# Two weighted passes of a graph network: the adjacency of two tiles kept in memory between them, dense products dealt out over chunks

## The chip, the cores and the metric

The kernel runs on one core of one Trainium2 chip. The metric is the device time of one execution in microseconds (us); the number that counts is the median of several runs.

## The reference

Four graph layers act one after the other on 6250 nodes with 128 features, over one list of 106,250 edges that is sorted by destination. Each layer is `x = x + layer(relu(layernorm(x)))`. The change touches only the fourth, a two-step graph convolution:

```
def gcn_conv(x, src, dst, ew, W, b, n):
    h = x @ W
    deg = jax.ops.segment_sum(ew, dst, num_segments=n)
    dinv = jnp.where(deg > 0, jax.lax.rsqrt(deg), 0.0)
    norm = dinv[src] * ew * dinv[dst]
    out = jax.ops.segment_sum(h[src] * norm[:, None], dst, num_segments=n)
    return out + b

def features(z):
    z = prelu(gcn_conv(z, src, dst, ew, W0, b0, n), prelu_w)
    z = prelu(gcn_conv(z, src, dst, ew, W1, b1, n), prelu_w)
    return z
```

Both steps sum rows over the same edges with the same weights `ew`; only the rows differ. In the kernel the sum of a step comes first and the product with W behind it, and the factors `dinv` are multiplied into the rows and the results.

## The kernel before, in words

The edges are padded to 106,496: 104 chunks of 8 tiles of 128 edges. Nodes lie in 49 blocks of 128, features on the partitions of `acc` [128, 6400], which collects the sums transposed. Four passes go over all chunks: n = 1 (attention), 2 (unweighted, with degrees), 3 and 4 (the two weighted steps above). Passes 3 and 4 run the same code with other tables. In front of them stands the first layer, a loop of its own with scatters.

In passes 3 and 4 ("mixed") a chunk's 8 tiles are done in two ways.

Six tiles are gathered ("thin"). SP loads the chunk's source indices into `idx` (L550), POOL issues one indirect gather of 128 rows per tile (L618) into one of four row buffers `G`, DVE writes a weighted one-hot `S` of the local destination per tile (L1644), and TensorE (PE) multiplies rows by one-hots, summing six tiles in one PSUM bank (L1103). DVE adds the bank to a window of 128 columns of `acc` (L1656).

Two tiles (`DENSE = 2`) are not gathered ("dense"). The destinations of one tile span at most 12 nodes (`SLOTS`). DVE writes two one-hots, of the low part of the source times the weight (L1631, 128 columns) and of source block and slot together (L1633, 600 columns). PE multiplies them (L1092, two halves of 300 columns, in PSUM `psA` and `psB`), which gives that tile's weighted adjacency, [128 low sources, 50 blocks x 12 slots]. ACT copies it into `dense` in SBUF (L878). After a turn of 8 chunks (`TURN`, 16 dense tiles, 192 columns per block) PE runs `dense_sums` in one go: 49 products, one per block, of the staged rows with 192 columns of adjacency, summed in `psC` (L1113). DVE then adds 12 columns per tile to `acc` during the next turn (L1667, 16 adds), and reads the node where each add begins from SBUF into a register first (L438).

The order on each engine is written out by hand: a turn is an unrolled loop body of 8 chunks, the first turn apart from the loop (`all_turns`), and engines meet by counting semaphores. Waits that matter here: POOL starts the gathers of chunk c when the sums of chunk c - 4 are done (the row buffer is free) and its indices have landed; SP loads the indices of chunk c when the rows of chunk c - 4 have landed; PE needs `made`, the one-hots, the rows and, for its bank, the add of two chunks before; DVE at chunk c adds the sums of chunk c - 1.

Between passes 3 and 4 a short stage multiplies by W0, applies bias and prelu, and writes table 4 to memory (L477), from which pass 4 gathers.

Of the kernel before, what the change touches and what calls it, by code (L numbers as in the profile page):

```python
# [31 lines left out]
P = 128  # L32
D = 128
# [10 lines left out]
DENSE = 2  # L44
TURN = 8
# [15 lines left out]
class Spot:  # L61
# [3 lines left out]
    def __init__(self, i, k):  # L65
        self.c = i * TURN + k
        self.r, self.use, self.k = k % ROWS, i * (TURN // ROWS) + k // ROWS, k % 2
        self.first = isinstance(i, int) and i == 0
        self.thin = bass.ds(self.c * TILES + DENSE, TILES - DENSE)

    def column(self, t):
        return bass.ds(self.c * TILES + t, 1)

# [8 lines left out]
def build_program(nc, a, out):  # L82
# [19 lines left out]
    NS = TURN * DENSE * SLOTS  # L102
    THIN = TILES - DENSE
# [5 lines left out]

    sums_dram = [nc.dram_tensor(f"sums_{q}", [ACC, D], F32, kind="Internal").ap() for q in range(SUMS)]  # L110

    with ExitStack() as ctx:
# [15 lines left out]
        arena = sb("arena", max(ACC, 6 * CHUNK) + 5 * CHUNK)  # L128
        top = arena[:, 0:max(ACC, 6 * CHUNK)]
# [13 lines left out]
        big = [arena[:, max(ACC, 6 * CHUNK) + k * CHUNK:max(ACC, 6 * CHUNK) + (k + 1) * CHUNK] for k in range(5)]  # L143
        dense = arena[:, 0:HIS * NS]
# [12 lines left out]
        attr = [sb(f"attr{k}", CHUNK, rows=RB1)[:, :] for k in range(2)]  # L157
# [23 lines left out]
        top_old = sb("top_old", P)  # L181
        top_diag = sb("top_diag", P)
# [10 lines left out]
        keyhots = [early[:, 2 * P + k * KEYS:2 * P + (k + 1) * KEYS] for k in range(2)]  # L193
        key = sb("key", E_COLS)
# [20 lines left out]
        lohot = sb("lohot", TILES * P, BF16)  # L215
        hihot = sb("hihot", TILES * BLOCKS, BF16)
        zeros = lohot[:, :].bitcast(F32)[:, 0:ACC // 16]
# [65 lines left out]
        mixed = sems("mixed", "made counted kept applied spread")  # L283

# [48 lines left out]

        def tiles_before(n):

            return (n - 3) * CHUNKS * DENSE
# [99 lines left out]
        def first_node(eng, c, t=0):  # L436

            return eng.value_load(dst_i[0:1, bass.ds(c * TILES + t, 1)], min_val=0, max_val=N - 1)  # L438
# [6 lines left out]
        def dense_at(col):  # L445

            return dense.rearrange("p (b h s) -> p b h s", b=2, s=NS)[:, :, :, col:col + SLOTS]
# [13 lines left out]
        def _(sp):  # L461
# [78 lines left out]
            def load_thin_indices(n):  # L540
                before = (n - 3) * (CHUNKS // ROWS)

                def turn(i):
                    for k in range(TURN):
                        at = Spot(i, k)
                        if n == 3 and at.first and k < ROWS:
                            sp.wait_ge(rows_in[at.r], 16 * TILES * 2 * TURNS)
                        else:
                            sp.wait_ge(mrows[at.r], 16 * THIN * (at.use + before))
                        sp.dma_start(idx[at.r][:, DENSE:TILES], a["src"][:, at.thin]).then_inc(midx[at.r], 16)  # L550
                return turn

            write_table(2)
            walk(sp, general, lw[2]["added"], [(load_indices(2), 0)], [load_indices(2)], [], 0)
            for n in (3, 4):
# [3 lines left out]
                with sp.Else():  # L559
                    all_turns(sp, load_thin_indices(n))  # L560
            for j in range(NJ):
# [10 lines left out]
        def _(pool):  # L572
# [33 lines left out]
            def thin_gathers(n):  # L606
                before = (n - 3) * (CHUNKS // ROWS)

                def turn(i):
                    for k in range(TURN):  # L610
# [4 lines left out]
                        pool.wait_ge(midx[at.r], 16 * (at.use + (before + 1)))  # L615
                        pool.sem_inc(turns, 1)
                        for t in range(DENSE, TILES):
# [63 lines left out]
        def _(act):  # L681
# [187 lines left out]
            def dense_kept(n):  # L869
                m = mixed  # L870

                def turn(i):
                    for k in range(TURN):
                        at = Spot(i, k)
                        for t in range(DENSE):
                            col = (k * DENSE + t) * SLOTS
                            act.wait_ge(m["counted"], at.c * DENSE + (t + 1 + tiles_before(n)))
                            A.copy(dense_at(col), counts_in((k * DENSE + t) % 2)).then_inc(m["kept"], 1)  # L878
                return turn

            def mixed_act(n):
                with act.If(general > 0):
                    pass
                with act.Else():
                    act.wait_ge(begun, n + 1)
                    all_turns(act, dense_kept(n))

# [16 lines left out]
        def _(pe):  # L904
# [175 lines left out]
            def mixed_turn(n):  # L1080
                m, s = mixed, lw[n]
                before = (n - 3) * (CHUNKS // ROWS)

                def dense_counts(at, k):

                    for t in range(DENSE):
                        b = (k * DENSE + t) % 2
                        pe.wait_ge(m["made"], at.c * DENSE + (t + 1 + tiles_before(n)))
                        if not (at.first and k * DENSE + t < 2):
                            pe.wait_ge(m["kept"], at.c * DENSE + (t - 1 + tiles_before(n)))  # L1090
                        for q in range(2):
                            ins = M.matmul((psA, psB)[b][:, q * 512:q * 512 + KEYS // 2], lohots[b],  # L1092
                                           keyhots[b][:, q * (KEYS // 2):(q + 1) * (KEYS // 2)], start=True, stop=True)
                        ins.then_inc(m["counted"], 1)

                def gathered_sums(at, k):

                    pe.wait_ge(s["onehot"], at.c + 1)
                    pe.wait_ge(mrows[at.r], 16 * THIN * (at.use + (before + 1)))
                    if not (at.first and k < 2):  # L1100
                        pe.wait_ge(s["added"], at.c - 1)
                    for t in range(DENSE, TILES):
                        ins = M.matmul((psD, psE)[at.k][:, 0:P], G[at.r][:, t * D:(t + 1) * D],  # L1103
                                       S[at.k][:, t * P:(t + 1) * P], start=(t == DENSE), stop=(t == TILES - 1))
                    ins.then_inc(s["sums"], 1)

                def dense_sums(i):

                    pe.wait_ge(m["kept"], (i + 1) * (TURN * DENSE) + tiles_before(n))
                    if not isinstance(i, int):  # L1110
# [713 lines left out]
```

## Time and profile before

| what | us |
|---|---|
| median of 3 runs (lowest to highest) | 5870.86 (5865.54 to 5871.86) |
| the profiled execution's own time | 5865.18 |
| its span, first to last instruction | 5862.7 |
| mean granted TensorE clock, share of full speed | 0.817 |
| busy: PE / PE weight loads / DVE / ACT / POOL | 4027 / 3409 / 3057 / 1530 / 4056 |

In the span, the first layer fills roughly the first 1700 us, the attention pass 1850 to 2910, pass 2 2970 to 4030, pass 3 4112 to 4935, and pass 4 4988 to 5812. A busy share over the whole span mixes these stages; a change inside passes 3 and 4 is read from their own stretch. In the rows further down, PE is the stream of matrix products and PEld that of weight loads, which overlap. One float32 product is two instructions on each, so 49 products show as 98. Where a line says "issue" as the releaser, the profile shows nothing that the engine waited for.

### The profile page before, as it was taken

The page shows a single profiled execution, that of the slowest core. Times are in us where ns is not written, and L with a number is a line of the kernel's source. Part 1 is how long each engine was busy: PE and PEld are TensorE (multiplying, and loading weights), DVE is VectorE, ACT ScalarE, POOL GpSimd, SP SyncE. Part 2 cuts the span into 40 slices and gives each one's busy share as a digit, 9 for nine tenths or more (in the row PEclk, how much of TensorE's full clock was granted, in tenths as well). Part 3 has the DMA queues.
Part 4 walks back from the last instruction along what each step waited for, and adds up shares of the span by engine and source line. Part 5 has one row for each costly group of instructions (what it writes and reads, how often), then busy time and mean ns, then how long its engine had stood idle before and what let it go on. Part 6 is the DMA issues. An engine that isn't in the chain of part 4 may idle for free.

```text
span 5862.7 us, 91689 instructions
## 1 busy us (share of the span) xinstructions
PE 4027.3 (69%) x23985; PEld 3408.7 (58%) x23985; DVE 3056.9 (52%) x9727; ACT 1529.7 (26%) x3323; POOL 4056.4 (69%) x3756
## 2 busy tenths in 40 slices
PE   3767777767754888888735555554777876777776
PEld 2655555555543777777724444443566665666665
DVE  3655555555526888888831111113455555455455
ACT  3444444444423444444310000001111111111111
POOL 0888888888852777777557777772777773777773
PEclk8877777777776888888877777777899998899997
DMA  6666666666652222222122222221222221222221
GB/s 197 131 116 109 116 117 117 113 112 117 109 98 57 55 55 55 55 55 55 39 59 53 53 53 53 53 53 38 55 53 53 53 53 43 55 53 53 53 53 44
DMA packets 413230, 426.51 MB, mean 73 GB/s; under 512 B 142575, under 2 KB 335704, under 8 KB 413048
## 3 DMA queue, kind: packets, MB, share of 16 engines
q0 software_dynamic: 212992, 247.31, 23.5%
q1 hardware_dynamic: 200056, 177.46, 10.8%
q14 instruction: 151, 1.24, 0.1%
q8 instruction: 31, 0.51, 0.0%
HBM read 337.34 MB, written 87.12 MB: 72 GB/s over the span
## 4 chain that ended last, share of the span: by engine, by line
issue 22%; POOL 22%; PE 21%; DMA 13%; DVE 12%; DVEq 7%; SPq 1%; ACT 1%; POOLq 0%; ACTq 0%
POOL G L600 13%; DMA sums<-G,idx 13%; POOL sums L643 9%; PE psC L1113 7%; PE psA L1040 4%; DVEq L438 4%; PE psC L1050 3%; DVE S L1644 3%; DVE early L1633 2%; PE psE L1103 1%; PE psE L1062 1%; DVE early L1631 1%; PE psD L1055 1%; DVE acc L1667 1%; DVE dloc L1638 1%
## 5 line engine op out<-in xcount | busy, mean ns | idle before, releaser
L600 POOL DMA_INDIRECT G<-table,idx x1664 | 1571.7, 945 | 611.3 <-issue 482.8
L618 POOL DMA_INDIRECT G<-table,idx x1248 | 1197.9, 960 | 565.1 <-issue 374.9
L643 POOL DMA_INDIRECT sums<-G,idx x832 | 1283.7, 1543 | 356.9 <-issue 194.0
L994 PE MATMUL psE<-arena,stage 128*128 128x128 f32 x832 | 211.3, 434 | 434.5 <-ACT G L794 434.4
L994 PEld LDWEIGHTS psE<-arena,stage 128*128 128x128 f32 x832 | 181.2, 321 | 519.1 <-ACT G L794 519.1
L1392 DVE TENSOR_TENSOR arena<-psB,G 128x1024 f32<-128x1024 f32 x104 | 127.3, 1224 | 646.9 <-PE psB L966 646.8
L878 ACT COPY arena<-psA 128x600 f32<-128x600 f32 x208 | 136.9, 658 | 1222.2 <-PE psA L1092 1222.2
L1113 PE MATMUL psC<-arena,stage 128*128 128x192 f32 x2548 | 430.4, 332 | 0.6 <-DVE acc L1667 0.3
L1113 PEld LDWEIGHTS psC<-arena,stage 128*128 128x128 f32 x2548 | 425.3, 195 | 2.4 <-DVE acc L1667 2.3
L1092 PE MATMUL psA<-early 128*128 128x300 f32 x832 | 271.9, 451 | 224.9 <-DVE early L1633 224.9
L966 PE MATMUL psB<-early,arena 128*128 128x128 f32 x1664 | 419.4, 390 | 0.0
L1667 DVE TENSOR_TENSOR acc<-acc,psC 128x12 f32 x416 | 69.9, 168 | 615.9 <-PE psC L1113 306.5
L966 PEld LDWEIGHTS psB<-early,arena 128*128 128x128 f32 x1664 | 363.5, 269 | 35.3
L1644 DVE TENSOR_SCALAR S<-iota,dloc,ew 128x128 f32<-128x128 f32 x1248 | 351.9, 371 | 30.1 <-DVE dloc L1638 5.5
L1135 PE MATMUL psD<-S,onesew 128*2 128x128 f32 x832 | 174.6, 398 | 256.1 <-DMA G<-table,idx 107.3
L1135 PE MATMUL psE<-S,onesew 128*2 128x128 f32 x832 | 172.9, 395 | 219.6 <-DMA G<-table,idx 108.0
L1092 PEld LDWEIGHTS psA<-early 128*128 128x128 f32 x832 | 148.7, 197 | 280.9 <-issue 249.8
L837 ACT ACTIVATE arena<-ident,G 128x128 f32<-128x128 f32 x832 | 254.3, 388 | 140.2 <-DMA G<-table,idx 139.8
L779 ACT ACTIVATE G<-psC,cut 128x128 f32<-128x128 f32 x416 | 118.6, 368 | 640.2 <-DMA sums<-G,idx 634.5
L1135 PEld LDWEIGHTS psD<-S,onesew 128*2 128x2 f32 x832 | 95.5, 118 | 321.4 <-issue 184.7
L737 ACT ACTIVATE degroot<-deg 128x98 f32<-128x98 f32 x2 | 0.6, 286 | 1057.8 <-DVEq L1576 1057.8
L1135 PEld LDWEIGHTS psE<-S,onesew 128*2 128x2 f32 x832 | 94.9, 117 | 283.9 <-issue 186.3
(286 smaller groups left out, 9056.3 us busy)
## 6 DMA issues: line engine op xcount, KB each, us to landing
acc<-in_src_row SPq DMA_DIRECT2D x104, 512.0 KB
arena<-in_dst_row SPq DMA_DIRECT2D x104, 512.0 KB
G<-table,idx POOLq DMA_INDIRECT x2912, 2.5
sums<-G,idx POOLq DMA_INDIRECT x832, 3.3
sums<-lohot SPq DMA_DIRECT2D x4, 3200.0 KB, 22.4
table<-stage SPq DMA_DIRECT2D x28, 448.0 KB, 3.0
G<-sums SPq DMA_DIRECT2D x16, 448.0 KB, 5.6
early<-table SPq DMA_DIRECT2D x104, 64.0 KB, 4.6
```

What stands on the lines that cost most here:

```text
L438: return eng.value_load(dst_i[0:1, bass.ds(c * TILES + t, 1)], min_val=0, max_val=N - 1)
L600: pool.indirect_dma_start(G[st.r][:, t * width:(t + 1) * width], None, tables[n], bass.IndirectOffsetOnAxis(ap=idx[st.r][:, t:t + 1], axis ...
L618: pool.indirect_dma_start(G[at.r][:, t * D:(t + 1) * D], None, tables[n], bass.IndirectOffsetOnAxis(ap=idx[at.r][:, t:t + 1], axis=0)).the ...
L643: pool.indirect_dma_start(sums_dram[t % SUMS], bass.IndirectOffsetOnAxis(ap=idx[st.r][:, t:t + 1], axis=0), G[st.r][:, t * D:(t + 1) * D], ...
L837: ins = A.activation(big[0][:, t * P:(t + 1) * P], ident[:, :], ACT.Copy, scale=G[st.r][:, t * TW + ZS:t * TW + ZS + 1])
L966: ins = M.matmul(psB[:, t * D:(t + 1) * D], big[4][:, t * P:(t + 1) * P], W["f2"][:, :], start=False, stop=True)
L994: ins = M.matmul(psE[:, at:at + D], same[st.k][:, t * P:(t + 1) * P], msg[st.k][:, t * D:(t + 1) * D], start=True, stop=True)
L1040: ins = M.matmul(psA[:, t * P:(t + 1) * P], hot(st)[:, t * P:(t + 1) * P], big[0][:, t * P:(t + 1) * P], start=True, stop=True)
L1092: ins = M.matmul((psA, psB)[b][:, q * 512:q * 512 + KEYS // 2], lohots[b], keyhots[b][:, q * (KEYS // 2):(q + 1) * (KEYS // 2)], start=Tru ...
L1113: ins = M.matmul(psC[:, 0:NS], stage[:, h * D:(h + 1) * D], dense[:, h * NS:(h + 1) * NS], start=(h == 0), stop=(h == BLOCKS - 1))
L1135: M.matmul(bank(st)[0:2, P:2 * P], onesew[slot(st)][:, 2 * t:2 * t + 2], S[slot(st)][:, t * P:(t + 1) * P], start=(t == 0), stop=(t == TIL ...
L1644: ins = V.tensor_scalar(S[at.k][:, t * P:(t + 1) * P], iota[:, :], dloc[at.k][:, t - DENSE:t - DENSE + 1], ew[:, at.column(t)], ALU.is_equ ...
```

## The change

The dense tiles go in groups of 4 chunks (`GROUP`) in place of 8, with two adjacency buffers, `dense[0]` and `dense[1]`, and a PSUM bank for each (`psC`, `psF`). A tile's 600 columns are a plane of 50 x 4 chunks x 12 slots, 2400 columns.

- Pass 3 still builds 2 tiles of each chunk. When a group's two planes are complete, SP stores them to a new tensor `adjacency` in memory: 128 x 4800 floats, 2.46 MB, 26 times.
- Pass 4 has 3 dense tiles a chunk and gathers 5. SP loads the two stored planes of a group; only the third is built (one pair of one-hots, one count, one copy a chunk).
- `dense_sums` is cut in four parts of 12, 12, 12 and 13 blocks, one behind the gathered sums of each chunk of the next group. A product has 96 columns in pass 3 (2 planes x 48) and 144 in pass 4; each group has 49, so there are twice as many. The last group's are a `tail` behind the loop.
- DVE's adds of a tile come 8 chunks after the tile, as before, but stand between the one-hots; the node is read by `clamped_node`, which clamps once on the chip and drops the check at each read.
- Some small buffers move into the arena (`attr`, `lohot`, `hihot`, `top_old`, `top_diag`) to make room.

```
 class Spot:
-        self.thin = bass.ds(self.c * TILES + DENSE, TILES - DENSE)
+        self.g = k // GROUP
+        self.group = i * 2 + self.g
...
+    for n, what in ((3, (2, 0, True, False)), (4, (3, STORED, False, False))):
+        mixes[n] = Mix(n, *what, CHUNKS, mixes.get(n - 1))
+    adjacency = nc.dram_tensor("adjacency", [GROUPS, P, STORED * PLANE], F32, kind="Internal").ap()
...
-                        sp.dma_start(idx[at.r][:, DENSE:TILES], a["src"][:, at.thin]).then_inc(midx[at.r], 16)
+                        sp.dma_start(idx[at.r][:, m.dense:TILES], a["src"][:, at.from_tile(m.dense)]).then_inc(midx[at.r], 16)
+                        if m.stored and k % GROUP == GROUP - 1 and not (at.first and at.g == 0):
+                            store_adjacency(m, Spot(i, 0) if at.g else Spot(i - 1, GROUP))
+                        if m.loaded and k == 0 and at.first:
+                            load_adjacency(m, Spot(0, 0))
+                            load_adjacency(m, Spot(0, GROUP))
+                        elif m.loaded and k % GROUP == GROUP - 1 and not at.first:
+                            load_adjacency(m, at)
+            def store_adjacency(m, at):
+                sp.wait_ge(mixed["kept"], m.made(at.group * GROUP + (GROUP - 1), m.built))
+                sp.dma_start(adjacency_of(at.group), dense[at.g][:, 0:STORED * PLANE]).then_inc(adj_moved[at.g], 16)
+            def load_adjacency(m, at):
+                if at.first:
+                    sp.wait_ge(begun, m.n + 1)
+                    sp.wait_ge(adj_moved[at.g], 16 * (GROUPS // 2))
+                else:
+                    sp.wait_ge(mixed["applied"], m.applied(at.group - 1))
+                sp.dma_start(dense[at.g][:, 0:STORED * PLANE], adjacency_of(at.group)).then_inc(adj_moved[at.g], 16)
...
-                        for t in range(DENSE, TILES):
+                        for t in range(m.dense, TILES):
                             pool.indirect_dma_start(
...
-                def dense_sums(i):
-                    pe.wait_ge(m["kept"], (i + 1) * (TURN * DENSE) + tiles_before(n))
-                    for h in range(BLOCKS):
-                        ins = M.matmul(psC[:, 0:NS], stage[:, h * D:(h + 1) * D], dense[:, h * NS:(h + 1) * NS],
+                def dense_sums(at, part):
+                    if part == 0:
+                        if m.built:
+                            pe.wait_ge(mixed["kept"], m.made(at.group * GROUP + (GROUP - 1), m.built))
+                        if m.loaded:
+                            pe.wait_ge(adj_moved[at.g], at.i * 16 + (GROUPS // 2 + 1) * 16)
+                        if not at.first:
+                            pe.wait_ge(mixed["spread"], m.spread(at.group * GROUP - GROUP, 0))
+                    for h in range(part * BLOCKS // GROUP, (part + 1) * BLOCKS // GROUP):
+                        ins = M.matmul(segments((psC, psF)[at.g][:, 0:m.dense * SEG], m.dense), stage[:, h * D:(h + 1) * D],
+                                       segments(dense[at.g][:, 0:m.dense * PLANE], m.dense)[:, :, h * SEG:(h + 1) * SEG],
                                        start=(h == 0), stop=(h == BLOCKS - 1))
...
                 def turn(i):
                     for k in range(TURN):
-                        dense_counts(Spot(i, k), k)
-                        gathered_sums(Spot(i, k), k)
-                    dense_sums(i)
+                        at = Spot(i, k)
+                        dense_counts(at, k)
+                        gathered_sums(at, k)
+                        if k >= GROUP:
+                            dense_sums(Spot(i, k - GROUP), k % GROUP)
+                        elif not at.first:
+                            dense_sums(Spot(i - 1, k + GROUP), k % GROUP)
...
-                        dense_hots(at, k)
-                        thin_onehot(at, k)
+                        for t in range(max(m.dense, m.built)):
+                            if t < m.built:
+                                dense_hot(at, k, t)
+                            if t == max(m.built - 1, 0):
+                                thin_onehot(at, k)
+                            if not at.first:
+                                add_dense(Spot(i - 1, k), k, t, at.c - 1)
                         if not (at.first and k == 0):
-                            before = Spot(i, k - 1) if k else Spot(i - 1, TURN - 1)
-                            add_gathered(before, None if at.first else (i - 1) * (TURN * DENSE) + k * DENSE)
-                        if not at.first:
-                            for t in range(DENSE):
-                                add_dense(i - 1, k, t, at.c)
+                            add_gathered(Spot(i, k - 1) if k else Spot(i - 1, TURN - 1),
+                                         None if at.first else m.spread(at.c - TURN, m.dense))
```

How the instructions stand at three places. First SP at the start of pass 4, its DMA issues in order. Before (L550 loads the indices of one chunk, `in_src` to `idx`):

```order
L550 DMA idx<-in_src 128x6 [waits mixed_rows0]
L550 DMA idx<-in_src 128x6 [waits mixed_rows1]
L550 DMA idx<-in_src 128x6 [waits mixed_rows2]
L550 DMA idx<-in_src 128x6 [waits mixed_rows3]
L550 DMA idx<-in_src 128x6 [waits mixed_rows0]
```

and with the change:

```order
L609 DMA idx<-in_src 128x5 [waits mixed_rows0]
L631 DMA arena<-adjacency 128x4800 [waits adj_moved0,begun]
L631 DMA arena<-adjacency 128x4800 [waits adj_moved1,begun]
L609 DMA idx<-in_src 128x5 [waits mixed_rows1]
L609 DMA idx<-in_src 128x5 [waits mixed_rows2]
L609 DMA idx<-in_src 128x5 [waits mixed_rows3]
```

Both first loads of adjacency, which wait for the start of the pass (`begun`), now stand ahead of the indices of the second chunk on SP.

Next SP inside the loop of pass 4, half a turn. Before, four index loads in a row:

```order
L550 ISA [waits mixed_rows0]
L550 DMA idx<-in_src 128x6
L550 ISA [waits mixed_rows1]
L550 DMA idx<-in_src 128x6
L550 ISA [waits mixed_rows2]
L550 DMA idx<-in_src 128x6
L550 ISA [waits mixed_rows3]
L550 DMA idx<-in_src 128x6
```

and with the change:

```order
L609 ISA [waits mixed_rows2]
L609 DMA idx<-in_src 128x5
L609 ISA [waits mixed_rows3]
L609 DMA idx<-in_src 128x5
L630 REGISTER_ALU
L631 ISA [waits mixed_applied]
L631 DMA arena<-adjacency 128x4800
L608 ISA
L609 ISA [waits mixed_rows0]
L609 DMA idx<-in_src 128x5
```

A load of 128 x 4800 floats, and a wait for PE's products of an earlier group (`mixed_applied`), now stand between the indices of every fourth chunk and those of the next.

Last DVE in the loop of pass 4, from the last one-hot of a chunk to the first of the next (L438 and L482 read a node into a register). Before:

```order
L438 TENSOR_LOAD dst_i
L438 ISA x2
L1655 REGISTER_ALU [waits l4_added,l4_sums]
L1656 ISA [waits mixed_spread]
L1656 TENSOR_TENSOR acc<-acc,psD 128x128
L438 ISA
L438 TENSOR_LOAD dst_i
L438 ISA x2
L1664 ISA
L1667 ISA [waits l4_added,mixed_spread]
L1667 TENSOR_TENSOR acc<-acc,psC 128x12
```

and with the change:

```order
L482 TENSOR_LOAD dst_i
L1767 REGISTER_ALU
L1770 ISA [waits l4_added,mixed_spread]
L1770 TENSOR_TENSOR acc<-acc,psC 128x12
L482 ISA
L482 TENSOR_LOAD dst_i
L1759 ISA [waits l4_added,l4_sums]
L1760 ISA [waits mixed_spread]
L1760 TENSOR_TENSOR acc<-acc,psD 128x128
```

The two instructions behind each read are gone, and the add of gathered sums (128 columns) stands behind the three adds of dense tiles (12 columns) where it stood ahead of two.

## Rows read from the trace of the kernel before

**Rows 1.** Windows of passes 3 and 4: length, busy of PE, PEld, DVE, ACT, POOL; clock; DMA share; GB/s.

```profile
4111.96:4897.40 785.44, 607.13 (x3233) 507.56 (x3234) 406.68 (x1422) 135.61 (x206) 596.21 (x621) 0.96 0.21 53
4988.20:5773.00 784.80, 608.22 (x3236) 507.84 (x3234) 406.25 (x1424) 135.60 (x206) 595.55 (x622) 0.96 0.22 53
```

**Rows 2.** POOL's gathers grouped, stretch of pass 4: xcount | busy, mean ns | idle before <-releasers.

```profile
L618 POOL DMA_INDIRECT G<-table,idx x624 | 598.8, 960 | 276.7 <-issue 188.3 <-DMA idx<-in_src 86.8 <-PE psE L1103 0.9
```

**Rows 3.** Timeline at the start of pass 4 (start, length, engine, line) and POOL's last gather.

```profile
4984.53 2.17 SPq L550 DMA_DIRECT2D idx<-in_src  x4
...
4985.79 0.06 DVE L1234 MEMSET viol<- 128x1 f32 x1 [2.20 <-ACT acc L720]
...
4987.78 1.17 POOL L618 DMA_INDIRECT G<-table,idx  x1 [86.83 <-DMA idx<-in_src]
...
5775.47 0.98 POOL L618 DMA_INDIRECT G<-table,idx  x1 [0.31 <-issue]
```

**Rows 4.** DVE's timeline over one chunk of pass 3, then DVE where the loop turns.

```profile
4443.72 0.22 DVE L1638 TENSOR_SCALAR dloc<-dst,first 128x6 f32 x1
4444.09 1.82 DVE L1644 TENSOR_SCALAR S<-iota,dloc,ew 128x128 f32<-128x128 f32 x6
4445.76 0.29 DVE L1656 TENSOR_TENSOR acc<-acc,psE 128x128 f32 x1
4446.79 0.17 DVE L1667 TENSOR_TENSOR acc<-acc,psC 128x12 f32 x1 [0.74 <-DVE acc L1656]
4447.79 0.17 DVE L1667 TENSOR_TENSOR acc<-acc,psC 128x12 f32 x1 [0.83 <-DVE acc L1667]
4448.05 0.36 DVE L1631 TENSOR_SCALAR early<-iota,srcf,ew 128x128 f32<-128x128 f32 x1
...
4449.45 0.22 DVE L1638 TENSOR_SCALAR dloc<-dst,first 128x6 f32 x1
...
4480.68 0.56 DVE L1631 TENSOR_SCALAR early<-iota,srcf,ew 128x128 f32<-128x128 f32 x1 [3.19 <-issue]
```

**Rows 5.** PE's groups: dense products, counts and gathered sums in pass 3; L1050 in pass 1.

```profile
L1113 PE MATMUL psC<-arena,stage 128*128 128x192 f32 x1176 | 198.7, 332 | 0.4 <-DVE acc L1667 0.3
...
L1092 PE MATMUL psA<-early 128*128 128x300 f32 x382 | 120.8, 439 | 110.9 <-DVE early L1633 110.9
...
L1103 PE MATMUL psE<-S,G 128*128 128x128 f32 x576 | 80.9, 293 | 32.7 <-issue 19.0 <-DVE S L1644 13.0
...
L1050 PE MATMUL psC<-mc_pair,arena 128*128 128x2 f32 x1648 | 201.9, 253 | 62.8 <-DVE mc_pair L1514 62.1 <-issue 0.2
```

**Rows 6.** DMA issues grouped: count, KB each, us from issue to landing.

```profile
G<-table,idx POOLq DMA_INDIRECT x2912, 2.5
...
table<-stage SPq DMA_DIRECT2D x1, 3234.0 KB, 14.3
...
table<-stage SPq DMA_DIRECT2D x1, 66.0 KB, 14.0
...
idx<-in_src SPq DMA_DIRECT2D x208, 3.0 KB, 1.7
```

**Rows 7.** Windows: within four stores of 3200 KB; then one of the first layer.

```profile
72.00:76.00 4.00, 2.81 (x21) 2.38 (x21) 0.00 (x0) 3.71 (x8) 0.00 (x0) 1.00 1.05 385
1020.00:1024.00 4.00, 3.48 (x16) 3.29 (x17) 0.00 (x0) 1.84 (x3) 3.39 (x3) 0.50 0.99 284
```

**Rows 8.** POOL's timeline inside that window of the first layer (a scatter).

```profile
1021.72 1.54 POOL L643 DMA_INDIRECT sums<-G,idx  x1 [0.30 <-issue]
```

**Rows 9.** Timeline at the ends of pass 3 and of pass 4.

```profile
4905.03 16.09 PE L1113 MATMUL psC<-arena,stage 128*128 128x192 f32 x98
...
4933.96 0.17 DVE L1667 TENSOR_TENSOR acc<-acc,psC 128x12 f32 x1 [0.66 <-DVE acc L1667]
...
5780.68 17.77 PE L1113 MATMUL psC<-arena,stage 128*128 128x192 f32 x98
...
5811.28 0.17 DVE L1667 TENSOR_TENSOR acc<-acc,psC 128x12 f32 x1 [0.66 <-DVE acc L1667]
```

More of the change, by code:

```diff
@@ L67, in __init__, with from_tile, made, spread @@
         self.r, self.use, self.k = k % ROWS, i * (TURN // ROWS) + k // ROWS, k % 2
-        self.first = isinstance(i, int) and i == 0
-        self.thin = bass.ds(self.c * TILES + DENSE, TILES - DENSE)
+        self.g = k // GROUP
+        self.group = i * 2 + self.g
+        self.i, self.first = i, isinstance(i, int) and i == 0
+    def from_tile(self, t):
+        return bass.ds(self.c * TILES + t, TILES - t)
     def column(self, t):
         return bass.ds(self.c * TILES + t, 1)
+class Mix:
+    def __init__(self, n, dense, loaded, stored, counts, chunks, before):
+        self.n, self.dense, self.loaded, self.stored, self.counts = n, dense, loaded, stored, counts
+        self.built, self.thin, self.chunks = dense - loaded, TILES - dense, chunks
+        self.index = before.index + 1 if before else 0
+        self.rows0 = before.rows0 + before.thin if before else 0
+        self.made0 = before.made0 + before.built * chunks if before else 0
+        self.spread0 = (before.spread0 + before.dense * chunks if before else 0) + 1
+    def made(self, c, j):
+        return c * self.built + (j + self.made0)
+    def spread(self, c, t):
+        return c * self.dense + (t + self.spread0)
+    def applied(self, group):
+        return group + self.index * (self.chunks // GROUP)
+    def rows(self, use):
+        return use * (16 * self.thin) + 16 * (self.rows0 * (self.chunks // ROWS))
+    def indices(self, use):
+        return use * 16 + 16 * (self.index * (self.chunks // ROWS))
 class Counter:
@@ L156, in build_program @@
         wf1 = early[0:RB1, 4 * D:5 * D]
-        attr = [sb(f"attr{k}", CHUNK, rows=RB1)[:, :] for k in range(2)]
+        attr = [arena[0:RB1, behind + k * CHUNK:behind + (k + 1) * CHUNK] for k in (5, 6)]
         attr += [acc[0:RB1, q * CHUNK:(q + 1) * CHUNK] for q in (4, 5)]
@@ L1080, in mixed_turn @@
             def mixed_turn(n):
-                m, s = mixed, lw[n]
-                before = (n - 3) * (CHUNKS // ROWS)
+                m, s = mixes[n], lw[n]
                 def dense_counts(at, k):
[L1086 to L1090, printed above, removed]
+                    for j in range(m.built):
+                        b = (k * m.built + j) % 2
+                        lo, keys = hots(m, b)
+                        pe.wait_ge(mixed["made"], m.made(at.c, j + 1))
+                        if not (at.first and k * m.built + j < 2):
+                            pe.wait_ge(mixed["kept"], m.made(at.c, j - 1))
@@ L1124, in weighted_pass, with tail @@
+                def tail():
+                    for part in range(GROUP):
+                        dense_sums(Spot(CHUNKS // TURN - 1, GROUP), part)
+                return turn, tail
             def weighted_pass(n):
```

169 lines of the change are left out of this document (97 added, 72 removed).

## The prediction, made blind

> **What bounds the kernel now.** The change lives in passes 3 and 4, so I read their windows first. Each is 785 us long, with POOL busy for 596 us and PE for 607 [rows 1]. That alone names no bound, because POOL's own gaps count as idle. The group of POOL's gathers settles it: 624 gathers of 960 ns, and of 276.7 us of idle time 86.8 lie ahead of the pass and 188.3 are "issue", a fixed 0.30 us between two gathers; PE made POOL wait for 0.9 us in the whole pass [rows 2]. From the first gather at 4987.78 to the end of the last at 5776.45 are 788.7 us, 1.264 us per gather [rows 3]. So POOL sets the pace: six gathers are a chunk of 7.58 us, and PE (607 / 104 = 5.84 us a chunk) and DVE follow. At the ends, POOL is done and others are on the path: from the last sums to the last add, 29.1 us in pass 3 and 30.8 in pass 4 [rows 9].
>
> **The change, part by part.**
>
> *One gather fewer per chunk of pass 4.* 104 x 1.264 = **131.4 us less**, if POOL stays the bound there. Its chunk becomes 5 x 1.264 = 6.32 us. Pass 3 keeps six, so its stretch stays. Both need the others to keep up:
>
> *PE.* A product is two instructions. Dense products took 198.7 / 1176 = 0.169 us per instruction at 192 columns, the counts 0.316 (four per tile: 1.26 us), the gathered sums 0.140 [rows 5]. New are 98 instructions per 4 chunks, 24.5 a chunk, where there were 12.25 (2.07 us). No row has 96 or 144 columns. The nearest below has 2 columns and the same weights: 201.9 / 1648 = 0.123 us; above stands 0.169. For 96 I take 0.123, since half of 0.169 lies under what the weights alone take; for 144 I take 0.127, three quarters of 0.169. Pass 3: 5.84 - 2.07 + 24.5 x 0.123 = 6.8 us a chunk (upper bound 7.9) against 7.58. Pass 4 also loses a count tile and a gathered tile: 5.84 - 1.26 - 0.28 - 2.07 + 24.5 x 0.127 = 5.3 (upper bound 6.4) against 6.32. Both stay below POOL. If 0.169 held, pass 3 would be 0.33 us a chunk over and pass 4 0.06, some 40 us in all.
>
> *DVE.* One chunk runs 5.73 us from `dloc` to `dloc` when DVE is not waiting [rows 4]: 2.0 for the one-hots of six tiles, 2 dense adds a full 1.0 us apart (0.17 of work, the rest the read of the node), and 1.4 for two pairs of dense one-hots. In pass 4 a pair (0.70) and a one-hot (0.27) go and a third add (1.0) comes: 5.76, less what the two instructions dropped behind each read were worth, which no row prices (0 to 0.1 each). Where the loop turns DVE idled for 3.19 us [rows 4]; before, that lay beside the block of dense products, now it lies open. A turn is then 8 x 5.76 + 3.2 = 49.3 us against POOL's 50.6. That is the thinnest margin in this sum. In pass 3 the reads stand behind one-hots that cover them, so DVE gets no slower.
>
> *Waits and queues.* DVE at the first chunk of a group waits for PE's last part of an earlier group, 3 us behind the sums of the chunk before. It then has three adds, one add of sums and one pair of one-hots (some 5 us) to do while PE has a count, five tiles and a part (5.3 us) with everything ready, so it holds nobody up. ACT in pass 3 waits for the store of two groups back, issued a group earlier, and PE in pass 4 for a load issued about five chunks ahead of use.
>
> *The transfers.* 128 x 4800 x 4 bytes are 2.46 MB, stored 26 times (every 30 us) and loaded 26 times (every 25). The rate: 385 GB/s in a window of big stores with nothing beside them, 284 GB/s beside scatters [rows 7], 231 over the 14.3 us of a store of 3234 KB with short rows [rows 6]. A transfer thus takes 6.4 to 10.6 us, plus about 2 to land. POOL is not slowed by them: inside the window of 284 GB/s its scatters kept 1.54 + 0.30 us [rows 8]. But SP's queue is one line: 66 KB issued behind the 3234 KB landed after 14.0 us, where indices alone take 1.7 [rows 6]. So indices behind an adjacency transfer land late. In the loop of pass 4, SP issues a load when rows of chunk 4g - 1 have landed and PE has done their sums and the last part (some 4.5 us); the next indices land 8 to 13 us on, at 13 to 18; POOL wants them after three more chunks and a fourth, at about 22. Covered, by 4 us at worst. In pass 3 there are 28 us for 13.
>
> *The start of pass 4.* Here nothing covers it. Both first loads wait for the start of the pass (4985.85, [rows 3]) and stand ahead of the second chunk's indices. 4.92 MB take 12.8 us at 385 GB/s and 21.3 at 231; with issue and landing the indices come between 5001 and 5010. The first chunk's five gathers end at 4987.8 + 6.3 = 4994.1. POOL stalls for 7 to 16 us; I take **10 more**, near the rate of the long rows.
>
> *The ends.* Pass 3: the last part of the group before (26 x 0.123 = 3.2) and the tail (98 x 0.123 = 12.1), then 8 adds of 0.83 [rows 9] are 21.9 us where there were 29.1: **7 less**. The adds of the group before run beside the tail. Pass 4: 3.3 + 12.4 + 12 x 0.83 = 25.7 for 30.8: **5 less**.
>
> *At nothing:* the moved small buffers, the clamp, and the stores' tail (group 24's store is issued some 30 us ahead of the end, and ACT's wait for it with it).
>
> **Sum.** -131 + 10 - 7 - 5 = -133 us. Against the profiled execution's own 5865.2 that is 5732; the median of the runs shown lies 5.7 us higher (0.1%), which I do not add. **Forecast 5732 us**, with its own range 5714 (no stall at the start, median of the lower kind) to 5750 (a stall of 16, the median's 5.7 on top, some waits).
>
> **The rivals.**
>
> *DVE becomes the bound of pass 4.* For it: the margin of 1.3 us per turn. Against it: the dropped instructions, and the read of the first add is covered by one-hots. With 6.7 us a chunk, if the turn of the loop and the waits add 0.5 each, 104 x (6.7 - 6.32) = 40: 5772.
>
> *Indices late in every group.* The load is issued late because PE is late, or shares the engines with gathers. Two groups form a loop: load, indices, four chunks of gathers (25.3), landing 2.5 [rows 6], sums and last part 4.6, the next load of the same buffer. With D from issue of a load to landing of the indices behind it, two groups take D + 32.4, and have 50.6; so D decides from 18 us. D = 21.5 costs 1.7 us a group, some 45 us: 5777.
> The Trainium skill (DMA: Bandwidth & Descriptors, Queues, rings and completion order) says that each DMA engine takes turns between its queues packet by packet. By that rule gathers and load slow each other while a load lasts, which is this rival; rows 7 and 8 show a load-like stream beside scatters losing a quarter of its rate and POOL none of its pace, so the rule bites little here.
>
> *Slower than before.* The same loop with a slow transfer: the gain of 133 is gone when the loss per group is 5.1 us, thus D = 18.2 + 10.2, about 28 us, or 2.46 MB at some 95 GB/s. At D = 32 the loss is 175 us, 5907. For it: no row shows 19,200 bytes per partition moving, nor a load of that shape. Against it: the slowest large transfer ran at 231.
>
> *The change doesn't do what it says,* or two losses together eat the gain: 5865.
>
> **How the numbers follow.** Forecast 0.70, DVE 0.13, late indices 0.08, slower 0.05, no change 0.04. The range takes in the forecast's own and both middle rivals with some room: **5714 to 5785**, leaving out under 2 in 10. A measurement of this kernel can tell 0.2%, 12 us, from no change. Faster by more: 0.70 + 0.13 + 0.08 = 0.91; within: 0.04; slower: 0.05.
>
> **What would show it.** In the profile after: pass 4 from first to last gather about 667 us (657 and the stall), with 520 gathers of 1.264; one idle of POOL of about 10 us behind the first five gathers, put down to an index load; no other long wait of POOL. PE near 5.3 us a chunk in pass 4 and 6.8 in pass 3, dense products 0.12 to 0.13 us each. Pass 3's stretch within 5 us of 789. Ends of 22 and 26 us. The prediction is wrong if POOL's idle time in the loop of pass 4 exceeds 0.3 us per gather: by waits for sums (PE or DVE bound) or for indices (the queue); or if pass 3's stretch grows.

## The result, and the profile after

The change brings the time from 5868.52 us (5864.38 to 5871.86, 8 runs) to **5733.33 us** (5730.57 to 5739.64, 8 runs): ratio of the times 0.9771 (95% interval [0.976, 0.9781]), or 135 us less. The forecast was 5732. The profiled execution took 5729.89 us, span 5728.1 (before 5865.18 and 5862.7).

First the windows of passes 3 and 4 from the first gather to the end of the last, in the columns of [rows 1]:

```profile
4118.42:4908.11 789.69, 689.22 (x4488) 614.25 (x4489) 414.45 (x1437) 135.62 (x206) 599.84 (x624) 0.92 0.40 131
4985.48:5649.94 664.46, 562.80 (x3844) 522.72 (x3843) 316.71 (x1209) 67.79 (x103) 497.36 (x520) 0.92 0.45 148
```

Pass 3 kept its length (789.0 before); pass 4 lost 124.2 us. PE is busy 689.2 / 104 = 6.63 us a chunk in pass 3 and 5.41 in pass 4, both under POOL's pace. The group of POOL's gathers in pass 4 tells whether POOL still sets it [rows 2]:

```profile
L700 POOL DMA_INDIRECT G<-table,idx x520 | 497.4, 956 | 244.5 <-issue 149.0 <-DMA idx<-in_src 88.7 <-PE psD L1189 4.9
```

It does: 520 gathers of 956 ns, the fixed 0.30 between them, and 4.9 us put down to PE's sums in `psD`, which are 16 of those same 0.30. Of the 88.7 us for indices 77.4 lie ahead of the pass, 9.24 in one place, the start of the pass [rows 3], and the other 2.1 are seven of the 0.30:

```profile
4982.24 0.36 SPq L609 DMA_DIRECT2D idx<-in_src  x1
4983.52 0.83 SPq L631 DMA_DIRECT2D arena<-adjacency  x2
...
4985.48 0.94 POOL L700 DMA_INDIRECT G<-table,idx  x1 [77.37 <-DMA idx<-in_src]
...
4990.63 0.94 POOL L700 DMA_INDIRECT G<-table,idx  x1 [0.30 <-issue]
5000.81 0.94 POOL L700 DMA_INDIRECT G<-table,idx  x1 [9.24 <-DMA idx<-in_src]
```

Behind the first five gathers POOL idles for 9.24 us, because the second chunk's indices stand behind both loads in SP's queue. The last rows are the two ends [rows 9], the closing products and the last add of each pass:

```profile
4912.66 3.04 PE L1203 MATMUL psC<-arena,stage 128*128 128x96 f32 x26
...
4915.54 11.11 PE L1203 MATMUL psF<-arena,stage 128*128 128x96 f32 x98
...
4930.03 0.17 DVE L1770 TENSOR_TENSOR acc<-acc,psF 128x12 f32 x1 [0.37 <-DVE acc L1770]
4930.57 0.17 DVE L1770 TENSOR_TENSOR acc<-acc,psF 128x12 f32 x1 [0.37 <-DVE acc L1770]
...
5657.95 12.17 PE L1203 MATMUL psF<-arena,stage 128*128 128x144 f32 x98
...
5676.55 0.17 DVE L1770 TENSOR_TENSOR acc<-acc,psF 128x12 f32 x1 [0.36 <-DVE acc L1770]
```

The adds at the end stand 0.54 us apart, where they stood 0.83 apart. Pass 3's end is 18.1 us long (4912.66 to 4930.74), pass 4's 22.0 (from the last group's first product at 5654.76).

Where the 134.6 us of span went, stretch by stretch (us):

| stretch | before | after | change | predicted |
|---|---|---|---|---|
| everything ahead of pass 3's first gather | 4112.0 | 4118.4 | +6.5 | 0 |
| pass 3, first to last gather | 789.0 | 789.7 | +0.7 | 0 |
| last gather to closing products | 4.1 | 4.6 | +0.5 | 0 |
| closing products to last add | 29.1 | 18.1 | -11.0 | -7 |
| last add to pass 4's first gather | 53.7 | 54.7 | +1.1 | 0 |
| pass 4, first to last gather | 788.7 | 664.5 | -124.2 | -131.4 + 10 |
| last gather to closing products | 4.2 | 4.8 | +0.6 | 0 |
| closing products to last add | 30.8 | 22.0 | -8.8 | -5 |
| the rest | 51.3 | 51.4 | +0.1 | 0 |

### The profile page after: what moved, and what is told of

Same layout as the page of the kernel before. It is cut to its first block, busy times and chain, and to the rows that moved or that the text cites. A ratio compares the mean times of both kernels' runs of the same rounds, so it can differ in the third digit from the quotient of the medians.

```text
span 5728.1 us, 94043 instructions
## 1 busy us (share of the span) xinstructions
PE 4062.8 (71%) x25909; PEld 3530.8 (62%) x25909; DVE 2971.4 (52%) x9519; ACT 1462.1 (26%) x3219; POOL 3955.4 (69%) x3652
## 4 chain that ended last, share of the span: by engine, by line
POOL 30%; PE 22%; issue 21%; DMA 16%; DVE 6%; DVEq 2%; SPq 1%; ACT 1%; POOLq 0%; ACTq 0%
DMA sums<-G,idx 14%; POOL G L682 13%; POOL sums L725 8%; POOL G L700 8%; PE psA L1126 4%; PE psC L1136 4%; PE psF L1203 3%; PE psC L1203 3%; PE psE L1189 1%; PE psD L1189 1%; DMA G<-table,idx 1%; PE psB L1178 1%; PE psA L1178 1%; DVEq L478 1%; PE psE L1148 1%
## 5 line engine op out<-in xcount | busy, mean ns | idle before, releaser
L682 POOL DMA_INDIRECT G<-table,idx x1664 | 1571.5, 944 | 611.9 <-issue 483.1
L700 POOL DMA_INDIRECT G<-table,idx x1144 | 1097.2, 959 | 533.0 <-issue 335.8
L961 ACT COPY arena<-psA 128x600 f32<-128x600 f32 x156 | 102.7, 658 | 962.2 <-PE psA L1178 962.2
L1203 PE MATMUL psC<-arena,stage 128*128 128x96 f32 (+1 forms) x2548 | 337.7, 293 | 0.0
L1203 PE MATMUL psF<-arena,stage 128*128 128x96 f32 (+1 forms) x2548 | 337.2, 293 | 0.0
L1748 DVE TENSOR_SCALAR S<-iota,dloc,ew 128x128 f32<-128x128 f32 x1144 | 319.7, 368 | 29.0 <-DVE dloc L1741 2.5
L1203 PEld LDWEIGHTS psC<-arena,stage 128*128 128x128 f32 x2548 | 331.0, 204 | 0.0
L1203 PEld LDWEIGHTS psF<-arena,stage 128*128 128x128 f32 x2548 | 330.9, 204 | 0.0
L1136 PE MATMUL psC<-mc_pair,arena 128*128 128x2 f32 x1664 | 203.9, 253 | 64.2 <-DVE mc_pair L1616 63.2
```

Source lines behind the costliest of these rows:

```text
L682: pool.indirect_dma_start(G[st.r][:, t * width:(t + 1) * width], None, tables[n], bass.IndirectOffsetOnAxis(ap=idx[st.r][:, t:t + 1], axis ...
L700: pool.indirect_dma_start(G[at.r][:, t * D:(t + 1) * D], None, tables[n], bass.IndirectOffsetOnAxis(ap=idx[at.r][:, t:t + 1], axis=0)).the ...
L1136: ins = M.matmul(psC[:, 2 * t:2 * t + 2], big[1 + slot(st)][:, t * P:(t + 1) * P], mcol["pair"][slot(st)][:, 0:2], start=True, stop=True)
L1203: ins = M.matmul(segments((psC, psF)[at.g][:, 0:m.dense * SEG], m.dense), stage[:, h * D:(h + 1) * D], segments(dense[at.g][:, 0:m.dense * ...
L1748: ins = V.tensor_scalar(S[at.k][:, t * P:(t + 1) * P], iota[:, :], dloc[at.k][:, t - m.dense:t - m.dense + 1], *(weight or (None, ALU.is_e ...
```

## The experiments

Runs are compared within a batch, which shares its runs of the kernel before (medians 5863.66, 5867.24 and 5862.08 us). Every edit is made in the changed kernel. One theory stands behind them: POOL's gathers set the pace of pass 4, so the gathers left out are the gain, and everything else has to stay hidden. The rivals: the gain comes from the spread products, the transfers cost, or DVE or PE sets the pace.

**The gathers: six in pass 4 again.** Two dense tiles a chunk, both loaded, none built.

```
-    ... (4, (3, STORED, False, False))):
+    ... (4, (2, STORED, False, False))):
```

> The change with pass 4 put back to two dense tiles: both are loaded, none is built, six tiles are gathered per chunk. Theory (POOL's count of gathers sets the time of pass 4): the stretch from first to last gather goes back from 664 to about 795 us (624 x 1.26 and the stall of 9 at the start), the whole to about 5862 us. Rival (the spread products or the lighter PE and DVE give the gain): most of the gain stays, 5733 to 5760 us.

Measured 5850.58 (5844.55 to 5865.80), ratio 0.9976 [0.9965, 0.9987]. With six gathers nearly all of the gain is gone: 13 us are left of 135, though the spread products, the lighter PE and DVE, the short ends and the stall (8.46 us here) are all there. Pass 4 takes 791.0 us from first to last gather. The rival falls.

**The spread alone.** Two dense tiles in both passes, built in both; no stores, no loads.

```
-    ... ((3, (2, 0, True, False)), (4, (3, STORED, False, False))):
+    ... ((3, (2, 0, False, False)), (4, (2, 0, False, False))):
```

> Only the groups of 4 chunks, the spread products and the unchecked node reads: both passes build two dense tiles and gather six, nothing is stored or loaded. Theory: both gather stretches stay at 785 to 789 us with no stall at the start of pass 4; only the ends shorten, 29 and 31 us from last sums to last add to about 18 each, so 5868 - 23 = 5845 us. Rival (the spreading itself carries the gain): under 5800 us.

> The kernel with the spread products only, again, as the yardstick for the halves on the same chip: about 5860. Whether the long gathers of pass 4 (797.6 us for 624) come back shows if they belong to this order of instructions or to that one execution: theory, within 3 us of 797.6; rival, nearer to 789.

Measured 5859.71 (ratio 0.9992 [0.9982, 1.0001]), and again 5859.23 (0.9996 [0.9986, 1.0005]). The rival falls, and of the theory's own 23 us only some 3 or 4 are there, which these intervals do not tell from nothing. The ends did shrink: from the add of the last sums to the last add 28.8 to 19.2 and 30.5 to 18.2 us, 22 together. But pass 4's stretch grew from 788.7 to 797.6 us, and to 797.0 in the second run, so this belongs to the order of the instructions. POOL's group in pass 4 of the first of these runs shows how:

```profile
L700 POOL DMA_INDIRECT G<-table,idx x624 | 607.7, 974 | 268.8 <-issue 189.9 <-DMA idx<-in_src 78.9
```

No wait was added; the gathers themselves became longer, 974 ns for 960 [rows 2]. The timeline says which:

```profile
5332.84 0.97 POOL L700 DMA_INDIRECT G<-table,idx  x1 [0.30 <-issue]
...
5334.03 0.52 DVE L1737 TENSOR_SCALAR early<-iotak,key 128x600 f32<-128x600 f16 x1
5334.11 1.26 POOL L700 DMA_INDIRECT G<-table,idx  x1 [0.30 <-issue]
...
5335.68 0.94 POOL L700 DMA_INDIRECT G<-table,idx  x1 [0.30 <-issue]
```

A gather that starts while DVE is inside the 600-column one-hot is longer on average. Over the pass, 80 gathers began so and took 1.066 us on average, 54 began in one of DVE's adds and took 1.013, and the 278 that began while DVE idled took 0.949. Of the some 20 us that are missing this is about 11 (9 in pass 4, 2 in pass 3); 5.4 more lie ahead of pass 3's first gather, where this edit changes nothing against the changed kernel.

**The one-hot in two halves**, on the kernel above and on the one with the indices first (below).

```
-    V.tensor_scalar(keys, iotak[:, :], ...).then_inc(mixed["made"], 1)
+    half = KEYS // 2
+    V.tensor_scalar(keys[:, 0:half], iotak[:, 0:half], ...)
+    V.tensor_scalar(keys[:, half:KEYS], iotak[:, half:KEYS], ...).then_inc(mixed["made"], 1)
```

> The kernel with the spread products only (two dense tiles a chunk in both passes, no stores, no loads), with each 600-column one-hot of DVE written in two halves of 300 columns; pass 2 writes its own so too. Theory: a gather that starts while DVE is inside that one-hot is held up until the instruction ends. In the run with the spread alone 80 gathers of pass 4 started inside one and took 1.07 us on average where the others took 0.95, and 54 started in the small add just ahead of one and took 1.01. Halves hold for half as long at most, so the mean gather of pass 4 falls from 0.972 to about 0.96 us and its stretch from 797.6 to about 791; pass 3 goes from 791.2 to about 789. The time falls by 5 to 10 us, to about 5852. Rival: gathers are long for another reason (memory, other transfers): their mean stays at 0.972 and the time within 3 us of the run with whole one-hots.

Measured 5840.49 (5838.04 to 5844.65) beside 5859.23 for whole one-hots in the same batch: 18.7 us less. POOL's group in pass 4:

```profile
L700 POOL DMA_INDIRECT G<-table,idx x624 | 596.2, 955 | 265.9 <-issue 189.9 <-DMA idx<-in_src 76.0
```

The mean gather falls to 955 ns (973 beside it), and gathers that begin inside a one-hot take 0.978 us. Pass 4's stretch goes from 797.0 to 786.0, pass 3's from 790.5 to 787.1: 14.4 us, more than the 5 to 10 expected. The gathers' length follows DVE's one-hots. The run with six gathers says the same from the other side: its pass 4 writes no wide one-hot at all, and its gathers are the shortest of the runs with six:

```profile
L700 POOL DMA_INDIRECT G<-table,idx x624 | 592.9, 950 | 275.2 <-issue 186.0 <-DMA idx<-in_src 88.3 <-PE psD L1189 0.9
```

The other 4 us of the median do not belong to the halves as far as the traces show. The profiled executions differ by 4.9 ahead of pass 3, where the edit changes nothing: against the words of the expectation, pass 2 writes no such one-hot, and its 832 gathers take 944 ns in both runs.

**Building the third tile in place of loading it.** No stores, no loads; three built in pass 4.

```
-    ... ((3, (2, 0, True, False)), (4, (3, STORED, False, False))):
+    ... ((3, (2, 0, False, False)), (4, (3, 0, False, False))):
```

> Pass 4 with three dense tiles that are all built there; nothing is stored or loaded. Theory: PE gets two more count tiles, 2 x 1.25 us, on 5.46 us a chunk: 7.96 us against POOL's 6.3, so PE becomes the bound, pass 4 takes 104 x 7.96 = 828 us from first to last gather, less the stall and pass 3's late end 5733 + 164 - 14 = about 5883 us (5860 to 5910), slower than before. Rival (POOL still sets the pace, so storing the adjacency was not needed): about 5717 us.

Measured 5923.30 (5920.44 to 5927.99), ratio 1.0098 [1.0082, 1.0115]: slower than before. The window and POOL's group of pass 4:

```profile
4989.53:5827.27 837.74, 765.00 (x4564) 614.50 (x4562) 464.26 (x1584) 199.09 (x302) 510.72 (x520) 1.00 0.17 42
```

```profile
L700 POOL DMA_INDIRECT G<-table,idx x520 | 510.7, 982 | 404.0 <-issue 131.6 <-PE psD L1189 113.6 <-PE psE L1189 81.9
```

PE is busy for 765 of 838 us (DVE for 464), and POOL waits 195 us for PE's sums, the fixed 0.30 of each included: PE sets the pace, 8.05 us a chunk. The direction was the theory's, its size 40 us too small: the stretch is 10 us longer than its 828, and 21 us more lie behind the last gather, where PE, now late, still has chunks to do (25.8 us to the closing products, 4.8 in the changed kernel). It is the stored adjacency that turns a gather less into time.

**All parts at once.** The four parts of the products run as one block at the first chunk of the next group.

```
-    if k >= GROUP:
-        dense_sums(Spot(i, k - GROUP), k % GROUP)
...
+    if k % GROUP == 0 and not (at.first and k == 0):
+        for part in range(GROUP):
+            dense_sums(Spot(i, 0) if k else Spot(i - 1, GROUP), part)
```

> The change with the products of a group in one block behind the sums of the next group's first chunk, not in four parts. Theory: the block of 98 products is 13.5 us in pass 4; DVE's one-hots run two chunks ahead during it, and block plus catching up come to about 26 us per group against POOL's 25.3, so between nothing and 1 us per group is lost: 5733 to 5760 us. Rival (POOL's three chunks ahead hide it all): 5733 us within 4. Second rival (the spread is needed): over 5770 us.

Measured 5785.08 (5783.02 to 5785.28), ratio 0.9863 [0.9847, 0.988], 52 us above the 5733.33 of the changed kernel, which did not run in this batch: outside what the theory allowed, and in the second rival's range. The timeline of one turn of pass 4 shows why:

```profile
5172.15 0.34 DVE L1735 TENSOR_SCALAR early<-iota,srcf,ew 128x128 f32<-128x128 f32 x1 [4.26 <-issue]
...
5173.07 2.36 PE L1178 MATMUL psA<-early 128*128 128x300 f32 x4 [6.01 <-DVE early L1736]
...
5177.36 12.64 PE L1203 MATMUL psF<-arena,stage 128*128 128x144 f32 x98
...
5193.03 1.21 POOL L700 DMA_INDIRECT G<-table,idx  x1 [4.08 <-PE psE L1189]
```

Where the loop turns, DVE idles for 4.26 us (some 3 in the changed kernel); PE, waiting for its one-hot, idles 6.01 us, then runs its count at half clock (2.36 us; 1.18 elsewhere) and begins its block. When the block is done POOL has used up its four row buffers and waits 4.1 us, about once per turn: 45.1 us over the pass, whose stretch is 711.0 for 664.5. The block in the middle of a turn costs POOL no such wait, so it is block and turn of the loop together. In the changed kernel a part of some 3 us stands behind every chunk instead, and POOL never waits for it. So the spread brings nothing that can be told by itself, but some 50 us of the gain need it.

**Indices first.** Both first loads of pass 4 stand behind the first four index loads.

```
-    if m.loaded and k == 0 and at.first:
+    if m.loaded and k == ROWS - 1 and at.first:
```

> The change with the first two adjacency loads of pass 4 issued behind the indices of its first four chunks, not behind those of the first. Theory (the indices wait in SP's queue behind 4.9 MB): the stall of 9.2 us behind the first five gathers goes, 5733 - 9 = about 5724 us. Rival (the gathers of the first chunks or PE wait for the loads anyway): the stall comes back at chunk 4, 5733 us.

> The changed kernel unaltered, for comparison on the same chip: 5733 us within 5.

> The kernel with the second chunk's indices ahead of the first loads, again, as the yardstick for the halves on the same chip: about 5716, 9 us below the changed kernel, with a stretch of pass 4 of about 657 us from first to last gather.

Measured 5716.02 (5711.15 to 5722.51), ratio 0.9743 [0.973, 0.9757], beside 5725.25 (5717.53 to 5728.99) for the changed kernel in the same batch: 9.2 us less, the stall and no more. The changed kernel itself came 8 us below its 5733.33 here, outside the 5 us allowed for, so the comparison is within the batch. In a second batch the edit took 5720.06 (5718.57 to 5725.09). Its timeline, to compare with the start shown above:

```profile
4974.54 2.18 SPq L609 DMA_DIRECT2D idx<-in_src  x4
4976.83 2.38 SPq L631 DMA_DIRECT2D arena<-adjacency  x2
...
4982.90 0.95 POOL L700 DMA_INDIRECT G<-table,idx  x1 [0.30 <-issue]
4984.15 0.94 POOL L700 DMA_INDIRECT G<-table,idx  x1 [0.30 <-issue]
```

The sixth gather follows the fifth at once, and pass 4 takes 656.6 us, 520 x 1.263.

**Indices first and halves.**

> The kernel with the second chunk's indices ahead of the first loads, with each 600-column one-hot in two halves. Theory: in pass 3 of the changed kernel 86 gathers started inside a one-hot and took 1.01 us, in pass 4 39 at 1.04, where others took 0.945, some 9 us in all; halves take back about half of it: 4 us less than with whole one-hots, some 5712 for 5716, more by the stretches than by the median. Rival: no change, 5716 within 3; or the extra instruction (0.1 us per tile) makes DVE late in pass 3: slower.

Measured 5714.98 (5710.06 to 5719.71), ratio 0.9749 [0.9733, 0.9766], 5.1 us below the 5720.06 beside it; the stretches give 2.6 (pass 3) and 1.4 (pass 4) of it. With four runs each, whose ranges overlap, this is the lowest median, by little.

**No transfers.** Stores and loads are left out with the waits for them, so pass 4 sums adjacency that is not this pass's.

```
-    store_adjacency(...)
-    load_adjacency(...)
-    act.wait_ge(adj_moved[at.g], i * 16)
-    pe.wait_ge(adj_moved[at.g], at.i * 16 + (GROUPS // 2 + 1) * 16)
```

> The change without its 52 adjacency transfers and the waits for them: pass 4 multiplies with what pass 3's last groups left in the buffers, so its sums are of other data (this part of the computation is left out). Theory (the transfers cost only the stall at the start, 2 us of late indices in the loop, and 5 us of late sums at the end of pass 3): 5733 - 16 = about 5717 us, and PE in pass 3 no longer waits for gathered rows (64 us of such waits). Rival (the transfers slow gathers or engines throughout): under 5700 us.

Measured 5716.82 (5707.77 to 5719.41), ratio 0.9746 [0.9731, 0.9761]: 8.4 below the changed kernel beside it, and level with the indices first. Pass 3 takes 789.95 us, with stores 789.7. So 52 transfers of 2.46 MB cost the stall at the start and nothing else that can be told in these runs. They are felt, though: in pass 3 of the changed kernel PE waits for gathered rows (first fence, the sums in `psD`), without stores hardly (second, where the line numbers are lower):

```profile
L1189 PE MATMUL psD<-S,G 128*128 128x128 f32 x624 | 105.9, 334 | 78.7 <-DMA G<-table,idx 64.6 <-issue 11.7 <-DVE acc L1760 2.4
```

```profile
L1176 PE MATMUL psD<-S,G 128*128 128x128 f32 x624 | 89.7, 298 | 75.4 <-issue 48.9 <-DVE S L1733 21.2 <-DMA G<-table,idx 5.2
```

So it seems that rows land later beside a store (these traces have no landing times of the gathers); PE takes up those 64.6 us out of its idle time, and POOL's pace stays.

**The check at each read put back.**

```
-    return nc.values_load(dst_i[...], engines=(DVE,), ..., skip_runtime_bounds_check_because=...)
+    return dve_now[0].value_load(dst_i[...], min_val=0, max_val=N - 1)
```

> The change with the check put back behind each of DVE's node reads in passes 3 and 4. By the trace of the change a read and add in the tail takes 0.54 us where it took 0.83, so the check is 0.29 us. Theory: DVE's chunk of pass 4 grows by 4 x 0.29 to about 6.0 us, and with 3.1 us at each turn of the loop to 6.4 against POOL's 6.3: DVE becomes the bound by a hair, 12 us in pass 4 and 6 at the two ends, about 5751 us (5740 to 5765). Rival (as the prediction priced it, at most 0.1 us each, or covered): 5733 to 5738 us.

Measured 5747.62 (5743.99 to 5754.82), ratio 0.9801 [0.9786, 0.9816], 22 us above the changed kernel beside it. Two dense adds (128x12) and the add of gathered sums (128x128) in the loop of pass 4, in this run and, second, in the changed kernel:

```profile
5445.00 0.17 DVE L1772 TENSOR_TENSOR acc<-acc,psF 128x12 f32 x1 [0.83 <-DVE acc L1772]
5445.99 0.17 DVE L1772 TENSOR_TENSOR acc<-acc,psF 128x12 f32 x1 [0.82 <-DVE acc L1772]
5446.67 0.94 POOL L701 DMA_INDIRECT G<-table,idx  x1 [2.34 <-DMA idx<-in_src]
5447.01 0.29 DVE L1762 TENSOR_TENSOR acc<-acc,psD 128x128 f32 x1 [0.85 <-DVE acc L1772]
```

```profile
5308.59 0.22 DVE L1741 TENSOR_SCALAR dloc<-dst,first 128x5 f32 x1
...
5310.99 0.17 DVE L1770 TENSOR_TENSOR acc<-acc,psC 128x12 f32 x1 [0.55 <-DVE acc L1770]
5311.70 0.17 DVE L1770 TENSOR_TENSOR acc<-acc,psC 128x12 f32 x1 [0.55 <-DVE acc L1770]
5312.44 0.29 DVE L1760 TENSOR_TENSOR acc<-acc,psD 128x128 f32 x1 [0.57 <-DVE acc L1770]
...
5313.41 0.23 DVE L1741 TENSOR_SCALAR dloc<-dst,first 128x5 f32 x1
```

An add comes 1.0 us behind the one before it with the check, 0.71 without: 0.29 us per read. With it a chunk of DVE takes about 6.1 us (two chunks from 5435.79 to 5447.98) where the changed kernel has 4.82 at its fastest; a turn of 8 chunks takes DVE 52.3 us (`dloc` at 5410.80 and 5463.09), more than POOL's 50.6, and PE, SP's loads and the indices behind them come late. That is the rival "DVE becomes the bound", brought about by one instruction pair: six gaps of POOL in pass 4 besides the stall, 10.7 us in all with the fixed 0.30 in each, and the last sums added 15.8 us behind the last gather (5.1 in the profile after).

## Why the prediction held, and where its terms were off

- **The gathers, -131.4.** Held. Pass 4 without its stall is 655.2 us for 520 gathers, 1.260 each (1.264 before). Six gathers again cost the gain, and building instead of loading cost more than the gain.
- **The start, +10.** Held: 9.24. The gather that waited for the second chunk's indices began at 5000.8, 17.3 us after the issue of the loads; 4.92 MB in that time are at least 284 GB/s, between the two rates that bounded the term [rows 6, 7]. (The prediction's own 284 GB/s "beside scatters" is all traffic of that window, the scatters' included, so the stream alone ran at less.)
- **The ends, -7 and -5.** Mis-sized: -11.0 and -8.8. The prediction gave the last adds the old 0.83 us each and let the dropped check be worth 0 to 0.1 per read; it is worth 0.29, so they stand 0.54 apart: 8 x 0.29 = 2.3 us and 12 x 0.29 = 3.5 us. Most of the rest in pass 3, some 1 us, is the tail's products, 0.113 us per instruction in place of 0.123.
- **DVE, "the thinnest margin".** The same term again: 4.82 us a chunk when DVE waits for nobody, not 5.76. The margin was 50.6 - 8 x 4.82 - 3.2 = 8.8 us a turn where the prediction had 1.3. But the 5.76 was too low as well: with the check put back a chunk takes 6.1 and a turn 52.3, which is no margin at all. The sum had no room for the read of the gathered sums' add. In the kernel before, one-hots cover it (4445.76, no idle time [rows 4]); behind the dense adds it lies open, 0.85 us with the check and 0.57 without. The two errors point opposite ways, and that the larger one was on the safe side was luck: the check, priced at 0 to 0.1, is what kept DVE from setting the pace. The chance given to that rival hung on a price that none of its rows showed.
- **PE.** 6.63 us a chunk in pass 3 (6.8 predicted) and 5.41 in pass 4 (5.3). The products of 144 columns take 172.3 / 1250 = 0.138 us per instruction (0.127), those of 96 columns 0.128 (0.123).
- **Transfers hidden in the loop.** Held. The prediction weighed the Trainium skill (DMA: Bandwidth & Descriptors, Queues, rings and completion order), by which a DMA engine takes its queues in turn. The trace agrees as far as PE's waits for rows go, 64.6 us with stores and 5.2 without; POOL's gathers in pass 4 have 956 ns with transfers and 954 without.
- **What the sum left out.** +6.5 us ahead of pass 3, which the profiled executions do not settle: in thirteen of them with the changed code or an edit of it, pass 3's first gather came between 4107.5 and 4129.2, in the one of before at 4112.0. With the small stretches this is +9.4 us, the ends gave 7.8 more than predicted and the gathers 2.8. That the total agrees within 1.3 us is in part these cancelling, and so in part luck; the forecast also started from 5865.2, where the runs of before have a median of 5868.52, so the change itself is 135.2 us for 133.

## What to carry to other kernels

Work may be moved off the engine that sets the pace only as far as the next engine has room: a tile built again was a loss, the same tile kept in memory a gain, and dealing its products out in parts, each in the gap behind a chunk, was worth some 50 us of that gain. On a queue shared by small loads that someone waits for and large ones that nobody waits for yet, issue the small ones first. A price that no row shows (here an instruction pair at each register read) may decide which engine sets the pace; look for it where the same step repeats, and price again a step that is moved away from the work that covered it.

## What the hardware showed that was not expected

**DVE's wide one-hot makes POOL's gathers longer.** The gather is a DMA, but POOL is busy with it for some 0.945 us, and in the lines shown for 1.26 when it starts 0.08 us into a 600-column one-hot of DVE (f32 out of f16). In halves the excess of gathers that begin so fell from 0.12 us (1.063 in the run beside it) to 0.03 (0.978), and the two stretches lost 14.4 us. The Trainium skill (SBUF — State Buffer, SBUF: two separate sides) says that DVE in some modes and GpSimd share a pair of ports under an "exclusive lock, not a bandwidth split", held for the whole instruction, and that a DMA issued by GpSimd can wait for it while its descriptors are written. By that rule shorter instructions hold for less, and the trace agrees. That the lock is the cause is argued from it; the runs show only that the length follows the one-hots. In the changed kernel, 39 gathers of pass 4 began so (1.040 us each), and 86 of pass 3 (1.011).

**The clock falls in a gap.** In the run with all parts at once, PE idled for 6.01 us where the loop turns, and the granted clock of the 4.4 us behind that was 0.50, the 1.2 GHz level, against 0.99, all but the 2.4 GHz level, in the block that followed:

```profile
5173.00:5177.40 4.40, 4.33 (x15) 3.63 (x16) 2.33 (x11) 0.66 (x1) 3.48 (x4) 0.50 0.22 60
5178.00:5190.00 12.00, 12.00 (x98) 12.00 (x97) 5.28 (x22) 0.00 (x0) 8.50 (x9) 0.99 0.23 56
```

The count and the gathered sums in it took 2.36 and 2.34 us for 1.18 and 1.28 in the chunks behind the block: here a gap in PE's work is paid twice, as the work behind it is on the path.
